# x loaded straight into its resident buffer, biases added in PSUM by rows of ones, GpSimd left with rstd and indirect transfers in threes and fours, k, v and x1 taken by ScalarE

### What is the reference?

```python
q = elu(x @ Wq + bq) + 1; k = elu(x @ Wk + bk) + 1; v = x @ Wv + bv      # split in heads
kv = einsum('bhsd,bhse->bhde', k, v); attn = einsum('bhsd,bhde->bhse', q, kv)
x1 = layernorm(x + (sigmoid(x @ Wg + bg) * attn) @ Wo + bo)
scores = softmax(x1 @ gate_w.T)               # 2 of 4 groups, then 4 experts
y = sum over the 4 experts of score * (silu(x1 @ w1[e]) * (x1 @ w3[e])) @ w2[e]
z = (silu(x1 @ ws1) * (x1 @ ws3)) @ ws2
out = layernorm(x1 + y + z)
```

### What was edited?

- x is loaded directly into `x_all` (one semaphore per batch, no buffer `x_in` to wait for), transposed from there, and x1 replaces it in place; `x1_sb` is gone.
- The output bias is added in PSUM by two products of a row of ones with the high and low half of the bias (two for each of four 128-token tiles); k's bias likewise. v's bias is added to the head sums by one more column of ones in v.
- ScalarE takes k and v out of PSUM in three activations for each tile (relu, exp, copy), and normalizes x1 (four activations with scale and bias). VectorE loses the bias add, the min and the normalization, and gets the low halves of the expert weights.
- GpSimd keeps rstd (now four small operations) and the indirect transfers. In batches 3 to 7 it issues twelve dispatches in groups of three, each group behind a wait on a TensorE event or on rstd; those of the second wave are issued in fours during the first wave, four for each 2.5 pairs; the gathers of the first wave go at one tile for each three pairs of the second wave.
- The combines of the first wave are spread over twelve pairs for each batch instead of eight, and two of the stores of finished batches are issued within the second wave instead of three.

The diff, cut to its core:

```diff
...
             def load_x(b):
-                sp.dma_start(x_in[:, :, :], x[b].rearrange("(t p) d -> p t d", p=P)).then_inc(x_loaded, 16)
+                sp.dma_start(x_all[:, b, :, :], x[b].rearrange("(t p) d -> p t d", p=P)).then_inc(x_loaded[b], 16)
...
-            with sp.Fori(1, WB) as b:
-                store_out(b - 1)
-                group(1, 2 * b + 3)
-                group(1, 2 * b + 4)
+            group(1, 5)
+            store_out(0)
+            for q in range(6, 9):
+                group(1, q)
+            store_out(1)
+            for q in range(9, last):
+                group(1, q)
             for r in range(-1, RING):
                 store_ys(1, RING * last + r, r % RING)
-            with sp.Fori(WB - 1, NB) as b:
+            with sp.Fori(WB - 2, NB) as b:
...
             def rstd_of(ln):
                 pool.wait_ge(mv_ready, ln + 1)
-                pool.tensor_tensor(var_eps[:, :], mv[:, :, 1], eps[:, :], ALU.add).then_inc(var_eps_ready, 1)
-                pool.wait_ge(var_eps_ready, ln + 1)
-                pool.tensor_tensor(rstd[:, :], var_eps[:, :], minus_half[:, :], ALU.pow).then_inc(rstd_ready, 1)
-
-            def split_lo(m):
-                pool.wait_ge(we_hi_ready, m + 1)
-                for s in range(2):
-                    c = 2 * m + s
-                    last = pool.tensor_tensor(we_lo[:, c, :], stage[:, s, :], we_hi[:, c, :], ALU.subtract)
-                last.then_inc(we_lo_ready, 1)
-
-            def x_plus_bias(b):
-                pool.wait_ge(x_transposed, KC * (b + 1))
-                for t in range(TT):
-                    last = pool.tensor_tensor(x_all[:, b, t, :], x_in[:, t, :], b_o[:, :], ALU.add)
-                last.then_inc(x_biased, 1)
-
-            def dispatch(b, tiles):
-
-                w = b // WB
-                if tiles[0] == 0:
-                    pool.wait_ge(slots_ready, b + 1)
-                    pool.wait_ge(x1_kept, b + 1)
-                for t in tiles:
-                    for j in range(TOP_K):
-                        pool.indirect_dma_start(xs_dram[w], bass.IndirectOffsetOnAxis(ap=slots[:, b, t, j:j + 1], axis=0),
-                                                x_all[:, b, t, :], None).then_inc(dispatched[b], 16)
+                pool.tensor_scalar(neg_mean[:, :], mv[:, :, 0], -1.0, None, ALU.mult)
+                pool.tensor_tensor(var_eps[:, :], mv[:, :, 1], eps[:, :], ALU.add).then_inc(rstd_step, 1)
+                pool.wait_ge(rstd_step, 2 * ln + 1)
+                pool.tensor_tensor(rstd[:, :], var_eps[:, :], minus_half[:, :], ALU.pow).then_inc(rstd_step, 1)
+                pool.wait_ge(rstd_step, 2 * ln + 2)
+                pool.tensor_tensor(shift[:, :], neg_mean[:, :], rstd[:, :], ALU.mult).then_inc(rstd_ready, 1)
+
+            def dispatch(some):
+
+                for k, j in some:
+                    b, t = k // TT, k % TT
+                    if t == 0 and j == 0:
+                        pool.wait_ge(slots_ready, b + 1)
+                        pool.wait_ge(x1_ready, b + 1)
+                    pool.indirect_dma_start(xs_dram[b // WB], bass.IndirectOffsetOnAxis(ap=slots[:, b, t, j:j + 1], axis=0),
+                                            x_all[:, b, t, :], None).then_inc(dispatched[b], 16)
...
+                if 0 < k < WT:
+                    pool.wait_ge(h_ready, NPAIR + (3 * k if k < WT - TT else 3 * WT - 13 + 2 * (k - WT + TT)))
...
-            x_plus_bias(0)
-            split_lo(0)
-            x_plus_bias(1)
-            rstd_of(0)
-            x_plus_bias(2)
-            split_lo(1)
-            for b in range(2, 5):
-                split_lo(2 * b - 2)
-                x_plus_bias(b + 1)
-                if b >= 3:
-                    dispatch(b - 3, range(0, 2))
-                rstd_of(b - 1)
-                split_lo(2 * b - 1)
-                if b >= 3:
-                    dispatch(b - 3, range(2, TT))
-            split_lo(PAIRS - 1)
-            x_plus_bias(6)
-            for b in range(5, NB + 1):
-                dispatch(b - 3, range(0, 2))
-                rstd_of(b - 1)
-                dispatch(b - 3, range(2, TT))
-            dispatch(NB - 2, range(TT))
-            dispatch(NB - 1, range(TT))
+            rows = [(k, j) for k in range(NB * TT) for j in range(TOP_K)]
+            for b in range(3):
+                rstd_of(b)
+            for b in range(3, NB):
+                at = 4 * SPREAD * (b - 3)
+                pool.wait_ge(kv_projected, TT * b + 2)
+                dispatch(rows[at:at + SPREAD])
+                if b > 3:
+                    rstd_of(b - 1)
+                dispatch(rows[at + SPREAD:at + 2 * SPREAD])
+                pool.wait_ge(q_projected, KC * (b + 1))
+                dispatch(rows[at + 2 * SPREAD:at + 3 * SPREAD])
+                pool.wait_ge(kv_summed, b + 1)
+                dispatch(rows[at + 3 * SPREAD:at + 4 * SPREAD])
+            first = WT * TOP_K
+            dispatch(rows[4 * SPREAD * (NB - 3):first])
+            rstd_of(NB - 1)
+            for i in range(WT):
+                if i > 0:
+                    pool.wait_ge(h_ready, 5 * i // 2)
+                dispatch(rows[first + TOP_K * i:first + TOP_K * (i + 1)])
...
-            def keep_x1(b):
-                act.wait_ge(x1_ready, b + 1)
-                act.activation(x_all[:, b, :, :], x1_sb[:, :, :], ACT.Copy).then_inc(x1_kept, 1)
+            def normalize_x1(b):
+                act.wait_ge(rstd_ready, b + 1)
+                for t in range(TT):
+                    last = act.activation(x_all[:, b, t, :], x_all[:, b, t, :], ACT.Identity, bias=shift[:, t:t + 1],
+                                          scale=rstd[:, t:t + 1])
+                last.then_inc(x1_ready, 1)
...
+            def take_kv(b, t, prev):
+
+                act.wait_ge(kv_projected, TT * b + t + 1)
+                if prev:
+                    act.wait_ge(kv_summed, b)
+                values = kv[:, t, D:].rearrange("p (c n) -> p c n", c=KC)[:, :, 0:P]
+                act.activation(kv[:, t, 0:D], kv_bank[t % 2][:, 0:D], ACT.Relu)
+                act.activation(k_exp[:, t, :], kv_bank[t % 2][:, 0:D], ACT.Exp)
+                act.activation(values, kv_bank[t % 2][:, D:].rearrange("p (c n) -> p c n", c=KC), ACT.Copy).then_inc(kv_taken, 1)
+
             def batch(b, prev, prev2, nxt, early=None, mid=None):
 
+                take_kv(b, 0, prev)
+                take_kv(b, 1, prev)
                 if prev2:
                     routing_exp(b - 2)
                 if early is not None:
                     split_hi(early)
+                take_kv(b, 2, prev)
+                take_kv(b, 3, prev)
                 if nxt:
                     xt_hi(b + 1)
+                if prev:
+                    normalize_x1(b - 1)
...
-                act.wait_ge(k_min_ready, b + 1)
-                act.activation(k_min[:, :, :], k_min[:, :, :], ACT.Exp).then_inc(k_exp_ready, 1)
                 q_parts(1)
                 if prev:
                     x1t_hi(b - 1)
                 if mid is not None:
                     split_hi(mid)
-                if prev:
-                    keep_x1(b - 1)
...
-            def kv_bias(b, t, prev):
-                dve.wait_ge(kv_projected, TT * b + t + 1)
-                if prev:
-                    dve.wait_ge(kv_summed, b)
-                dve.tensor_tensor(kv[:, t, :], kv_bank[t % 2][:, :], b_kv[:, :], ALU.add).then_inc(kv_biased, 1)
...
+            def split_lo(m):
+                dve.wait_ge(we_hi_ready, m + 1)
+                dve.tensor_tensor(we_lo[:, 2 * m:2 * m + 2, :], stage[:, :, :], we_hi[:, 2 * m:2 * m + 2, :],
+                                  ALU.subtract).then_inc(we_lo_ready, 1)
...
-            def batch(b, prev, prev2, nxt, plan=None):
+            def batch(b, prev, prev2, nxt, early=None, late_split=None, plan=None):
                 if prev:
                     apply_gate(b - 1, prev2)
-                kv_bias(b, 0, prev)
-                kv_bias(b, 1, prev)
                 if prev2:
                     routing_tail(b - 2)
                 if prev:
                     residual(b - 1, prev2)
-                kv_bias(b, 2, prev)
-                kv_bias(b, 3, prev)
-                dve.wait_ge(kv_biased, TT * (b + 1))
-                dve.tensor_scalar(k_min[:, :, :], kv[:, :, 0:D], 0.0, None, ALU.min).then_inc(k_min_ready, 1)
-                if prev:
-                    normalize(x1_rows, x1_rows, b - 1, x1_ready)
                 if nxt:
                     xt_lo(b + 1)
-                if isinstance(b, int) and b == NB - 1:
-                    x_plus_bias(b)
-
-                def q_elu(c):
-
+                dve.wait_ge(kv_taken, TT * (b + 1))
+                dve.scalar_tensor_tensor(kv[:, :, 0:D], k_exp[:, :, :], 1.0, kv[:, :, 0:D],
+                                         ALU.min, ALU.add).then_inc(k_ready, 1)
+                if early is not None:
+                    split_lo(early)
+                for c in range(KC):
```

(128 more changed lines are left out.)

46 lines of the change are left out of this document (20 added, 26 removed).

### Where does the old version spend its time?

How to read it: one execution, slowest core, us unless ns; L and a number is a source line. 1 busy time by engine, 2 the same in 40 slices (tenths; PEclk the granted TensorE clock), 3 DMA queues, 4 the chain that set the end, 5 groups by cost and what they waited for, 6 DMA issues and landing times.

```text
span 770.2 us, 13397 instructions
## 1 busy us (share of the span) xinstructions
PE 522.9 (68%) x3490; PEld 369.0 (48%) x3491; DVE 449.1 (58%) x1236; ACT 275.8 (36%) x546; POOL 326.6 (42%) x348
## 2 busy tenths in 40 slices
PE   3987929291977782579998777397484969974600
PEld 1554615161544352457886656276372758532300
DVE  3578753665567764247775443157373756463774
ACT  3243422242143240146665453255242546310100
POOL 3243357678567665700000003423544420475764
PEclk9998959696989997669999999599795989985755
DMA  6205363625453322446667677356574765333333
GB/s 178 88 28 177 102 213 102 226 96 211 144 199 109 115 99 95 137 126 206 189 203 233 218 220 218 110 179 193 150 222 145 220 199 189 93 94 104 116 109 102
DMA packets 98903, 118.57 MB, mean 154 GB/s; under 512 B 9761, under 2 KB 88625, under 8 KB 98865
## 3 DMA queue, kind: packets, MB, share of 16 engines
q1 hardware_dynamic: 86032, 84.55, 34.4%
q0 software_dynamic: 12288, 33.57, 13.9%
q10 hardware_dynamic: 544, 0.00, 0.0%
HBM read 55.17 MB, written 62.91 MB: 153 GB/s over the span
## 4 chain that ended last, share of the span: by engine, by line
PE 28%; DVE 19%; issue 16%; POOL 13%; another core or an unknown queue 9%; SPq 7%; ACT 5%; DMA 3%; ACTq 0%; DVEq 0%; POOLq 0%
POOL expert_in L440 5%; PE t L1322 3%; DVE x_all L1046 3%; PE h_even L1137 3%; PE h_even L1139 2%; PE h_odd L1137 2%; PE h_even L1138 2%; POOL we_lo L423 2%; PE h_odd L1139 2%; PE h_odd L1138 2%; PE t L1144 2%; POOL wa_stage L450 2%; DVE x_sb L701 2%; SPq L318 2%
## 5 line engine op out<-in xcount | busy, mean ns | idle before, releaser
L440 POOL DMA_INDIRECT expert_in<-x_all,slots x128 | 128.1, 1001 | 54.7 <-issue 35.8
L450 POOL DMA_INDIRECT q_fm<-expert_out,result_of x32 | 31.9, 998 | 224.2 <-DMA expert_out<-q_exp 185.7
L1015 DVE TENSOR_TENSOR xsT_lo<-t,xsT_hi 128x512 bf16<-128x512 f32 x96 | 66.1, 689 | 65.8 <-ACT xsT_hi L601 54.9
L1137 PE MATMUL h_odd<-xsT_hi,we_hi 128*128 128x256 f16 x192 | 55.0, 286 | 28.4 <-issue 14.8
L450 POOL DMA_INDIRECT wa_stage<-expert_out,result_of x64 | 63.0, 985 | 19.2 <-issue 18.7
L1322 PE MATMUL t<-ident,kv 128*128 128x128 f32 x384 | 62.2, 287 | 11.3 <-DVE x_all L991 8.8
L601 ACT ACTIVATE xsT_hi<-t 128x512 f16<-128x512 f32 x96 | 56.6, 590 | 32.5 <-remote 28.6
L1137 PE MATMUL h_even<-xsT_hi,we_hi 128*128 128x256 f16 x192 | 55.8, 290 | 11.5 <-issue 7.3
L622 ACT ACTIVATE wa_hi<-x_sb 128x256 f16<-128x256 f32 x96 | 40.0, 417 | 61.5 <-DVE x_sb L1026 57.7
L1144 PE MATMUL t<-ident,x_sb 128*128 128x128 f32 x64 | 15.4, 420 | 67.1 <-DVE xT_lo L653 52.8
L1348 PE MATMUL y<-we_hi,wa_hi 128*128 x96 | 27.8, 289 | 42.4 <-DVE wa_lo L1035 26.8
(11 more groups left out here) (206 smaller groups left out, 1430.2 us busy)
## 6 DMA issues: line engine op xcount, KB each, us to landing
kv<-expert_in SPq DMA_DIRECT2D x96, 256.0 KB
expert_out<-k_min SPq DMA_DIRECT2D x48, 256.0 KB
expert_out<-q_exp SPq DMA_DIRECT2D x48, 256.0 KB
expert_in<-wa_stage SPq DMA_DIRECT2D x16, 512.0 KB
expert_in<-wa_stage SPq DMA_DIRECT2D x32, 256.0 KB
stage<-in_L_ffn_w SPq DMA_DIRECT2D x48, 128.0 KB
x_in<-in_L_attn_x SPq DMA_DIRECT2D x8, 512.0 KB
out<-gated SPq DMA_DIRECT2D x8, 512.0 KB
```

The costliest lines, as they stand in the source:

```text
L440: pool.indirect_dma_start(xs_dram[w], bass.IndirectOffsetOnAxis(ap=slots[:, b, t, j:j + 1], axis=0), x_all[:, b, t, :], None).then_inc(dis ...
L450: pool.indirect_dma_start(y_got[i][:, j, :], None, ys_dram[w], bass.IndirectOffsetOnAxis(ap=result_of[:, b, t, j:j + 1], axis=0)).then_inc ...
L1015: dve.tensor_tensor(xsT_lo[r % 2][:, :, :], t_bank[r % 2][:, :].rearrange("p (c n) -> p c n", c=KC), xsT_hi[r % 2][:, :, :], ALU.subtract) ...
L1137: pe.matmul(dst, sta_hi, mov_hi, start=start, stop=False)
```

### How long did it take before?

| | |
|---|---|
| median of three runs | 771.43 us (771.18 to 775.17) |
| the profiled execution | 771.96 us, its span 770.2 us |
| TensorE busy | 522.9 us (68%) |
| VectorE busy | 449.1 us (58%) |
| GpSimd busy | 326.6 us (42%) |
| ScalarE busy | 275.8 us (36%) |
| mean granted TensorE clock | 0.853 of full speed |
| chain that ended last | TensorE 28%, VectorE 19%, issue 16%, GpSimd 13% |

### Did it help?

Run time went down by 4.6%.

The changed kernel takes 737.86 us (median of ten runs, 734.95 to 746.62) against 772.4 us (ten runs): a ratio of 0.9542, 95% interval 0.9499 to 0.9584, so 4.6% faster. All ratios are formed from undisturbed runs alone, without those in a slower state, so they differ a little from the quotients of the medians. The profiled execution has a span of 737.6 us against 770.2 us.

The account below looks back on a forecast made before the run. The prediction saw reachable loss in GpSimd's queue in weight-splitting batches and in second-wave stalls from gathers, combines and store order. Sum: 771 - 16 (batches) - 40 (second wave) + 12 (first wave) = 727 us, 8 in 10 between 698 and 758.

Parts of the forecast that it names:

- GpSimd's queue set the pace of the batches that split weights: First stage: without splits and bias adds on GpSimd, batches 2 to 4 take 31 us rather than 38.
- ScalarE and TensorE get longer work, later batches last 28 us: First stage, a batch: ScalarE some 5 us more, TensorE about 2 us of ones rows; later batches 28 us, 4 us lost.
- Dispatches moved into the first wave cost 12 us there: First wave of expert pairs: 64 dispatches move in, with the DMA engines at 0.68; 12 us lost.
- The second wave gains 40 us from gathers and combines spread out: Second wave, 4.4 us a pair against 2.7: gathers, combines and store order stall it; twelve pairs a batch gain 40 us.
- The way to the other side: Rival: dispatches stall first wave 1.7 us a pair, about 68 us; batches keep pace; 783 us; slower by over 0.5%: 0.08.

### Why was the prediction right?

**GpSimd's queue set the pace of the batches that split weights; without splits and bias adds they would last 31 us rather than 38, about 16 us gained in all.** Right, and this is the main cause of the measured gain: rstd, the reciprocal standard deviation of the norm, no longer stands in GpSimd's in-order queue behind the low halves of the weights and the additions of the output bias. In the traces, the three intervals from rstd to rstd in these batches are 25.3, 35.5 and 29.9 us, 30.2 on average, where they took 37.0, 39.2 and 37.8; the last rstd comes 15.3 us earlier. With low halves and bias adds put back on GpSimd, and its dispatches in their old order, the kernel took 772.36 us, 1.0004 of the kernel before; with only the dispatches in their old order it took 740.75 us, 0.9517. The two jobs are therefore 4.9%, about 38 us, more than the whole gain of 4.6%. They are worth more than the 15.3 us seen between before and after because the rest of the change in the first stage costs time as long as they stay on GpSimd: with the two jobs back, the last rstd came at 284.8 us, 17.3 us later than in the kernel before. The low halves alone, put back on GpSimd, brought the ratio to 0.9773, about 18 us, or about 10 us by the two shortest of the four runs; the trace shows 8.9 us up to the seventh rstd.

The work itself is also shorter where it went: VectorE writes the low halves of two experts (128x1536) in 1.75 us, GpSimd took 1.65 us for one (128x768). The forecast had 4 us a batch for it, and it takes 3.5. The Trainium skill, GPSIMD Engine Reference, section Engine selection, gives GpSimd as about twice as slow as VectorE for elementwise work on two inputs; the ratio of 1.9 in these rows agrees.

**ScalarE and TensorE get longer work, later batches last 28 us.** Right in size, 28.6 and 26.8 us for the next two. Not foreseen were 34.2 us for the last batch of the profiled execution and 35.5 us for the second of the three that split weights. In both, the output projection ran at a granted clock of 0.50 and took 10.5 us; elsewhere at full clock it takes 5.7 to 5.8. ScalarE's queue also stands up to 5 us at a time for the next load of expert weights, but this does not explain the long batch: with the dispatches in their old order ScalarE waited longer, 12.5 instead of 9.7 us, and the batch took 27.2 us, with the projection at full clock in 5.8 us. TensorE's extra work was put too low and ScalarE's too high: up to the first silu of an expert pair TensorE is busy 27.2 us longer, 3.4 us a batch and not 2, and ScalarE 26.1 us longer, 3.3 us a batch and not 5. With the output bias's rows of ones left out the ratio was 0.942 instead of 0.9542.

**Dispatches moved into the first wave cost 12 us there.** Right in size: the first wave takes 170.4 instead of 157.5 us. The kernel before was not free of dispatches there, though: 14 of them start in its first wave and 60 in the new one, so 46 moved in and not 64. But the other side of the same move was not in the sum: between the last rstd and the first silu the kernel before had 26.5 us of GpSimd work and took 42.9 us; the changed one has 5.7 us of it and takes 29.3 us. With the dispatches back in their old order this stretch took 42.3 us and the first wave 157.6 us, and the kernel as a whole the same time. Moving the dispatches gained nothing that can be measured; the term of +12 should have stood beside one of -13.

**The second wave gains 40 us from gathers and combines spread out.** This is the term that was mis-sized: it gained 16.4 us (188.2 to 171.8 us). The prediction took the slow pace of that wave for a matter of crowding, which an even spacing would nearly cure. The runs show a cost of the gathers that this spacing does not remove: with the 64 gathers of the first wave left out, and all combines, norms and stores kept, the second wave took 123.8 us, so that evenly spaced gathers still cost 48 us, the granted clock of 0.91 instead of 1.00 included. The combines, which the prediction named beside them, do not stall the wave: with all of them in it, it ran at 2.6 us a pair. With the old order of gathers, combines and stores it took 187.0 us.

**The sum.** 727 us was forecast and 737.9 us measured, inside the range of 698 to 758 us. The second wave was put 23.6 us too well, and the turn before the first wave, which was put at no change, 13.6 us too badly; that the second error takes back more than half of the first is luck. By stages the measured gain is 15.3 us in the batches, 13.6 in the turn and 16.4 in the second wave, less 12.9 in the first wave. The way to the other side, dispatches that stall the first wave by 1.7 us a pair, did not come: it lost 0.27 us a pair (12.9 us over 48). The 783 us given for that way (68 us lost in the first wave, and batches that keep their old pace) do not follow from its own terms: they still count the 16 us gained in the batches. Without them it comes to 771 - 40 + 68 = 799 us.

### What carries over to other kernels?

When an in-order queue holds both a short result that everyone waits for (here rstd, 1 us) and long work that nobody waits for at once (low halves, bias adds, dispatches), read how long the other engines wait for the short one, and move the long work out before it is spread or reordered. Which of the moves counts is found by undoing them separately: here the low halves and bias adds cost 38 us when put back, and the old order of the dispatches nothing. Moving transfers from one stage to another has to be counted in both stages: here it was 13 us won and 13 us paid. Where a stage slows with a certain kind of transfer in it, leave the transfers out once before counting on spacing: here the spaced transfers still cost 48 us, and the old order only 9 to 16 us more.

### What did the runs show of the hardware?

- **A row of ones costs more than its columns when it stands between float32 products.** The output projection took 3.62 us a batch as 16 float32 passes in a row; with four pairs of one-row float16 products among them it takes 5.7 us at full clock, 2.07 us more, 0.52 us for a pair. Two float16 products of 256 columns and 128 rows in a row take 0.22 us: they start 0.11 us apart at full clock in the expert pairs. Without the rows the projection was 3.6 to 3.7 us again, in the six batches at full clock. TensorE's timeline after, in a stretch where the granted clock is 0.50:

```profile
118.97 1.22 PE L1175 MATMUL y<-wo_sb,gated 128*128 128x256 f32 x2 [6.03 <-DVE gated L683]
120.12 0.39 PE L1180 MATMUL y<-bo_hi,ones 1*128 1x256 f16 x1
120.31 0.42 PE L1180 MATMUL y<-bo_lo,ones 1*128 1x256 f16 x1
120.66 2.08 PE L1175 MATMUL y<-wo_sb,gated 128*128 128x256 f32 x4
```

  and the two windows before and in it:

```profile
106.00:116.00 10.00, 6.94 (x50) 2.88 (x47) 2.58 (x16) 2.73 (x4) 7.20 (x8) 1.00 0.99 335
118.00:124.00 6.00, 5.03 (x12) 2.64 (x13) 4.72 (x30) 1.29 (x5) 2.48 (x3) 0.50 0.70 214
```

  TensorE had waited 6.03 us for VectorE's gated product; the clock, at its 2.4 GHz level in the first window, is at 1.2 GHz in the second, and this projection takes 10.5 us, nearly three times the 3.62 us of before. It took 10.5 us in two of the eight batches of the profiled execution and 7.4 us in two more. Without the rows of ones the clock fell in the same two batches, to 0.65 and 0.55 in the projection, so the rows alone do not bring it down.

- **Indirect transfers slow the other engines, not only GpSimd.** A gather of 128 rows of 1 KB costs the pairs of the second wave 0.75 us (48.0 us for 64), with the DMA engines 67% busy and no engine full. On the chain of waits, 39.7 us of that wave are "issue" or "another core or an unknown queue" and 5.4 us a wait for the load of a pair, where the wave without gathers has 18.3 us of "issue" and neither of the others. The trace does not show what is contended for. Dispatches cost less: 60 of them started in the first wave instead of 14 and it became 12.9 us longer, 0.28 us for each more.
